# Another issue order in the step loops of all five engines of an attention and int8 feed-forward kernel

## The chip, the cores and the metric

One core of a Trainium2 chip runs the whole program. The metric is the device time of one execution in microseconds, as the median of several runs. The engines are TensorE (PE; its weight loads are shown apart as PEld), VectorE (DVE), ScalarE (ACT), GpSimd (POOL) and SyncE (SP, which issues most DMAs).

## What is computed

Tokens `x` of 4 sequences, 512 tokens each, 256 features. One attention block with 32 query heads and 8 key/value heads of width 64, rotary positions and a causal mask, then an int8 feed-forward layer, each on a layer norm and each added to the residual:

```python
h = _layernorm(x)
q, k, v = h @ Wq, h @ Wk, h @ Wv          # 32, 8, 8 heads of 64
q, k = apply_rope(q, pos), apply_rope(k, pos)
attn = softmax(where(causal, q @ k.T / 8, min))
x = x + (attn @ v) @ Wo
q8, scale = per_token_quant_int8(_layernorm(x))
x = x + float16((q8 @ weight.T) * scale * w_scale + bias)
```

## The kernel before

The work runs in 32 steps, `s` from 0 to 31: one step is one sequence (`s // 8`) with one key/value head and its four query heads. Every engine has a loop over `s` with its own hand-written order of small functions; an engine executes its list strictly in that order, and semaphores tie the lists together. So a function that has to wait holds up everything behind it on its engine.

A step has four query tiles `v` of 128 tokens, handled in the order of their index in the sequence 0, 3, 2, 1, so with 1, 4, 3 and 2 blocks of keys, ten blocks `t` in all. The main chain is this:

- PE `scores(s, a)`, L719 and L720: eleven groups `a` in three PSUM banks `s_bank`. Group 0 holds tile 0 with all heads, groups 1 to 4 are tile 1 (512 keys, one head each), 5 to 8 tile 2 (384 keys), 9 and 10 tile 3 (two heads each, 256 keys). A group waits until the exponentials of three groups earlier have emptied its bank.
- DVE `maxima(s, a)`, L1368 and L1376, then ACT `exponentials(s, v, h)`, L1035, into five slots of `prob`. `exponentials(s, 2, ...)` needs the slots that `turn(s, 0)` to `turn(s, 2)` have read.
- PE `turn(s, t)`, L740, transposes a block into one of two banks `t_bank`; ACT `keep_probT`, L1048, and DVE `keep_probT_low`, L1356, split it into two float16 halves; PE `attend(s, t)`, L756, sums values into `o_bank`.
- DVE `invert_sums`, L1388, and `normalise_output`, L1399; PE `turn_output(s, v)`, L807, into the one bank `ot_bank`; ACT `keep_oT`, L1061, and DVE `keep_oT_low`, L1410; PE `out_product(s, v)`, L623, into the one bank `x_bank`; DVE `add_product`, L1420. The last tile of step `s - 1` is finished in step `s`.

Beside it the queries of the next steps are made. PE `project(s + 2, j)` and, in even steps, `project_keys(s + 2)` (L623, into `x_bank`); ACT `keep_raw`, L967, and `keep_raw_keys`, L977; SP `swap_halves` (L305) and `swap_key_halves` (L315), four DMAs each; POOL `rotate_first`, `rotate_second`, `rotate_sum` (L441, L447, L455) and the same for keys (L462, L469, L477); ACT `keep_high`, L996 (written to `wv`); POOL `keep_low`, L493; SP `place_queries` (L339 for the high half, L343 for the low half) into `qT`, which `scores(s + 1, 0)` waits for. POOL also splits the next projection weights (L423, L427) and loads others (L394).

In steps 11 to 14, 19 to 22 and 27 to 30 one tile of the sequence that is done goes through the feed-forward layer: PE `turn_quant`, L782 (in `ot_bank`), DVE `keep_quant`, L1456, PE `ffn_product`, L796 (in `x_bank`), DVE `scale_product`, L1466. Steps 8, 16 and 24 add layer-norm statistics on DVE.

## Time and profile before

| | |
|---|---|
| median of 3 runs | 790.52 us (788.55 to 790.67) |
| the profiled execution: its own time | 787.56 us |
| its span, first to last instruction | 785.7 us |
| busy: PE, PEld, DVE, ACT, POOL | 94%, 82%, 81%, 79%, 73% |
| granted TensorE clock | 0.993 of full speed |
| DMA | 90.97 MB, 116 GB/s |

A busy share counts the time in which an instruction of the engine is shown as running. Matmuls overlap, and their ends are modelled, so the distance between the starts of two neighbours says more of PE than the length of one.

### The profile page before, as it was taken

How to read it: one execution, taken by the hardware profiler on the slowest of the kernel's cores; microseconds unless marked ns; L12 is line 12 of the kernel's file. 1: busy time of each engine (PE TensorE's matmuls, PEld its weight loads, DVE VectorE, ACT ScalarE, POOL GpSimd, SP SyncE). 2: the span in 40 equal slices, each digit the busy share in tenths (PEclk: the TensorE clock that was granted, in tenths of full speed). 3: DMA queues.
4: the chain of work that ended last, by engine and by line, in shares of the span. 5: the costliest groups of instructions: out<-in, count | busy, mean ns of one | idle time of the engine just before them, and what ended most of it. 6: DMA issues, size and time to landing. Idle time of an engine off the chain costs nothing.

```text
span 785.7 us, 23151 instructions
## 1 busy us (share of the span) xinstructions
PE 740.3 (94%) x7974; PEld 645.0 (82%) x7974; DVE 634.8 (81%) x1641; ACT 623.6 (79%) x1733; POOL 570.3 (73%) x524
## 2 busy tenths in 40 slices
PE   4899999999999999999999999999999999999893
PEld 3678898888888888888888888888888888888772
DVE  6767788877888888887788888878788888887887
ACT  4688888887877798788778887888788778887873
POOL 4558868787768886887886887878786898686402
PEclk9999999999999999999999999999999999999997
DMA  8346545555555554554654454455544555354300
GB/s 271 67 115 148 136 104 134 120 130 122 123 121 128 117 116 100 124 123 103 144 125 105 109 126 109 115 124 127 119 113 109 124 131 124 83 122 99 92 2 27
DMA packets 56994, 90.97 MB, mean 116 GB/s; under 512 B 12592, under 2 KB 19248, under 8 KB 56880
## 3 DMA queue, kind: packets, MB, share of 16 engines
q1 hardware_dynamic: 53808, 79.02, 43.9%
q0 software_dynamic: 3072, 10.49, 5.2%
q8 instruction: 65, 1.06, 0.6%
q14 instruction: 49, 0.40, 0.2%
HBM read 16.06 MB, written 2.10 MB: 23 GB/s over the span
## 4 chain that ended last, share of the span: by engine, by line
PE 66%; ACT 12%; DVE 9%; issue 6%; DMA 3%; SPq 2%; POOL 1%; ACTq 0%; POOLq 0%; DVEq 0%
PE x_bank L623 21%; PE t_bank L740 15%; PE o_bank L756 11%; ACT prob L1035 8%; PE s_bank L719 7%; PE s_bank L720 6%; DVE probT L1356 3%; PE ot_bank L807 3%; DVE neg_max L1368 2%; PE t_bank L623 2%; DMA qT<-wv 2%; PE s_bank L725 2%; SPq L305 1%; DVE o_norm L1399 1%; DMA prob<-in_w_value 1%
## 5 line engine op out<-in xcount | busy, mean ns | idle before, releaser
L1035 ACT ACTIVATE prob<-s_bank,neg_max 128x384 f32<-128x384 f32 (+3 forms) x512 | 266.9, 532 | 62.6 <-DVE neg_max L1376 32.8
L1356 DVE SCALAR_TENSOR_TENSOR probT<-t_bank,probT 128x512 f16<-128x512 f32 x320 | 215.8, 683 | 28.2 <-ACT probT L1048 27.3
L1048 ACT ACTIVATE probT<-t_bank 128x512 f16<-128x512 f32 x320 | 189.0, 602 | 38.0 <-PE t_bank L740 35.6
L740 PE MATMUL t_bank<-ident,prob 128*128 128x128 f32 x1280 | 198.7, 278 | 6.6 <-ACT prob L1035 4.0
L719 PE MATMUL s_bank<-kT,qT 128*128 128x384 f32 (+3 forms) x512 | 175.9, 359 | 7.2 <-ACT prob L1035 6.0
L493 POOL TENSOR_TENSOR wv<-raw,wv 128x512 fp32r<-128x512 f32 x62 | 79.5, 1283 | 118.6 <-ACT wv L996 118.6
L740 PEld LDWEIGHTS t_bank<-ident,prob 128*128 128x128 f32 x1280 | 142.6, 141 | 27.4 <-ACT prob L1035 11.5
L1376 DVE CUSTOM_DVE_ANT_0 s_bank<-s_bank,mask_row 128x512 f32<-128x512 f32 (+1 forms) x256 | 156.1, 641 | 3.9 <-PE s_bank L720 0.4
L720 PE MATMUL s_bank<-kT,qT 128*128 128x384 f32 (+3 forms) x512 | 156.8, 322 | 0.0
L756 PE MATMUL o_bank<-value,probT 128*128 128x64 f16 x3840 | 138.5, 193 | 0.0
L756 PEld LDWEIGHTS o_bank<-value,probT 128*128 128x128 f16 x3840 | 131.4, 98 | 6.0
L623 PE MATMUL x_bank<-xT,wg 128*128 128x512 f32 x468 | 126.1, 404 | 1.0 <-DVE xT L1271 1.0
L623 PE MATMUL x_bank<-wo,oT 128*128 128x256 f32 x768 | 119.8, 291 | 1.4 <-DVE oT L1410 1.4
L719 PEld LDWEIGHTS s_bank<-kT,qT 128*128 128x128 f32 x512 | 96.7, 189 | 27.8 <-ACT prob L1035 14.0
L623 PEld LDWEIGHTS x_bank<-wo,oT 128*128 128x128 f32 x768 | 101.3, 189 | 7.9 <-DVE oT L1410 5.1
L1035 ACT ACTIVATION_READ_ACCUMULATOR prob<-s_bank,neg_max 128x1 f32 x512 | 107.1, 209 | 0.0
L1368 DVE TENSOR_REDUCE neg_max<-s_bank 128x2 f32<-128x512 f32 (+1 forms) x96 | 65.8, 686 | 44.9 <-PE s_bank L725 43.3
L720 PEld LDWEIGHTS s_bank<-kT,qT 128*128 128x128 f32 x512 | 97.4, 190 | 2.9
L623 PEld LDWEIGHTS x_bank<-xT,wg 128*128 128x128 f32 x468 | 83.0, 188 | 15.7 <-POOL wg L427 1.4
L455 POOL TENSOR_TENSOR raw<-raw,swp 128x512 f32<-128x512 f32 x64 | 82.3, 1286 | 13.4 <-DVE raw L1287 6.5
L447 POOL TENSOR_TENSOR swp<-swp,sin 128x512 f32<-128x512 f32 x64 | 82.6, 1290 | 8.9 <-DMA swp<-raw 8.3
L1061 ACT ACTIVATE oT<-ot_bank,pow_rows 128x256 fp32r<-128x256 f32 x128 | 60.8, 475 | 27.1 <-PE ot_bank L807 26.7
(125 smaller groups left out, 986.9 us busy)
## 6 DMA issues: line engine op xcount, KB each, us to landing
qT<-wv SPq DMA_DIRECT2D x248, 128.0 KB, 2.4
swp<-raw SPq DMA_DIRECT2D x320, 64.0 KB, 2.1
kT<-key_pair SPq DMA_DIRECT2D x128, 128.0 KB, 2.4
wg_raw<-in_w_group POOLq DMA_DIRECT2D x16, 384.0 KB, 4.8
wg_raw<-in_w_group POOLq DMA_DIRECT2D x16, 256.0 KB, 3.7
resid<-in_x SPq DMA_DIRECT2D x4, 512.0 KB, 8.6
out<-resid SPq DMA_DIRECT2D x16, 128.0 KB, 2.0
wo_stage<-in_w_out SPq DMA_DIRECT2D x4, 256.0 KB, 3.8
```

The lines of the kernel that those rows point to most:

```text
L447: nc.gpsimd.tensor_tensor(swp[j][:, :], swp[j][:, :], sin[:, :], ALU.mult).then_inc(rope_second, 1)
L455: nc.gpsimd.tensor_tensor(raw[j][:, :], raw[j][:, :], swp[j][:, :], ALU.add).then_inc(rope_done, 1)
L623: last = nc.tensor.matmul(out_ap, left(a, k), right(b, k), start=(k == 0 and (a, b) == (HI, HI)), stop=(k == n - 1 and (a, b) == (LO, HI)))
L719: nc.tensor.matmul(bank, q, kT[s % 2][:, HI, 0:n], start=(at == 0), stop=False, skip_group_check=True)
L720: last = nc.tensor.matmul(bank, q, kT[s % 2][:, LO, 0:n], start=False, stop=(len(heads) == 1), skip_group_check=True)
L740: last = nc.tensor.transpose(t_bank[B % TURN_BANKS][:, h * P:(h + 1) * P], prob[:, B % PROBS, h, :], ident[:, :])
L756: last = nc.tensor.matmul(o_bank[:, h * HEAD_DIM:(h + 1) * HEAD_DIM], probT[B % TURNED][:, a, h, :], value[:, c, b * Q_TILES + k, g * HEAD ...
L1035: nc.scalar.activation(prob[:, slot:slot + blocks, h, :], s_bank[G % SCORE_BANKS][:, at * n:(at + 1) * n].rearrange("p (k n) -> p k n", n= ...
L1048: nc.scalar.activation(turned_half[B % TURNED][HI], t_bank[B % TURN_BANKS][:, :], ACT.Copy, scale=PROB_SCALE).then_inc(probT_hi, 1)
L1356: nc.vector.scalar_tensor_tensor(out=turned_half[B % TURNED][LO], in0=t_bank[B % TURN_BANKS][:, :], scalar=PROB_SCALE, in1=turned_half[B % ...
L1368: nc.vector.tensor_reduce(neg_max[:, s % 2, u:u + len(heads)], s_bank[G % SCORE_BANKS][:, 0:len(heads) * n].rearrange("p (h n) -> p h n", ...
L1376: nc.vector.tensor_tensor_reduce(bank, bank, mask_row[:, SEQ - n:SEQ], -1.0, UNBOUNDED, ALU.add, ALU.min, neg_max[:, s % 2, u:u + 1]).then ...
```

## The change

Only the order of the calls in the five step loops is different. No function, tile, buffer or transfer is added or taken away. The core of the diff:

```diff
@@ SP
                 place_queries(s + 1, 0)
+                if s % 2 == 0:
+                    load_wo(s + 2)
+                    load_wo(s + 3)
+                place_queries(s + 1, 1)
                 swap_halves(s + 2, 0)
-                place_queries(s + 1, 1)
...
+                swap_halves(s + 2, 1)
                 for f in biased_tiles(s - 1):
                     store_tile(f)
                 place_keys(s + 2)
-                swap_halves(s + 2, 1)
-                if s % 2 == 0:
-                    load_wo(s + 2)
-                    load_wo(s + 3)
...
@@ POOL
-                keep_low(s + 1, 0)
                 rotate_first(s + 1, 1)
                 rotate_second(s + 1, 1)
+                keep_low(s + 1, 0)
                 rotate_sum(s + 1, 1)
                 rotate_keys_first(s + 2)
+                keep_low(s + 1, 1)
                 rotate_keys_second(s + 2)
+                rotate_keys_sum(s + 2)
...
                 rotate_second(s + 2, 0)
                 rotate_first(s + 2, 0)
+                load_group_weights(s + 5)
...
@@ PE
                 scores(s, 4)
-                scores(s, 5)
                 project_keys(s + 2)
                 turn_output(s - 1, 3)
+                scores(s, 5)
                 scores(s, 6)
+                attend(s, 0)
                 turn(s, 1)
-                attend(s, 0)
                 turn(s, 2)
+                scores(s, 7)
+                turn_quant(done_tile(s))
                 out_product(s - 1, 3)
-                turn_quant(done_tile(s))
-                scores(s, 7)
+                scores(s, 8)
                 turn(s, 3)
-                scores(s, 8)
+                turn_output(s, 0)
+                scores(s, 9)
                 ffn_product(done_tile(s))
-                scores(s, 9)
-                turn_output(s, 0)
+                attend(s, 1)
                 turn(s, 4)
+                scores(s, 10)
+                attend(s, 2)
                 project(s + 2, 0)
-                scores(s, 10)
...
+                scores(s + 1, 0)
                 turn_output(s, 2)
-                scores(s + 1, 0)
@@ ACT
                 exponentials(s, 1, 3)
-                keep_high(s + 1, 0)
+                keep_raw_keys(s + 2)
                 keep_oT(s - 1, 3)
-                keep_raw_keys(s + 2)
                 keep_probT(s, 1)
+                exponentials(s, 2, 0)
                 keep_probT(s, 2)
-                exponentials(s, 2, 0)
                 exponentials(s, 2, 1)
+                keep_high(s + 1, 0)
                 exponentials(s, 2, 2)
+                keep_oT(s, 0)
                 keep_probT(s, 3)
+                exponentials(s, 2, 3)
                 keep_probT(s, 4)
-                exponentials(s, 2, 3)
+                exponentials(s, 3, 0)
+                keep_high(s + 1, 1)
                 keep_raw(s + 2, 0)
...
@@ DVE
                 maxima(s, 4)
+                keep_probT_low(s, 0)
                 maxima(s, 5)
-                keep_probT_low(s, 0)
-                keep_oT_low(s - 1, 3)
                 maxima(s, 6)
                 invert_sums(s, 0)
+                keep_oT_low(s - 1, 3)
+                normalise_output(s, 0)
                 keep_probT_low(s, 1)
+                keep_quant(done_tile(s))
+                maxima(s, 7)
                 add_product(s - 1, 3)
-                normalise_output(s, 0)
                 keep_probT_low(s, 2)
-                keep_quant(done_tile(s))
-                maxima(s, 7)
...
```

On ACT, step 19, from the second exponential of tile 1 to the exponentials of tile 2; before, then now (`wv<-raw0` is `keep_high(20, 0)`, `oT` is `keep_oT(18, 3)`, `4x128` and `3x128` are the tiles with four and three blocks):

```order
L1048 ACTIVATE probT2<-t_bank0 128x512
L1035 ACTIVATE prob,row_sum<-s_bank2,neg_max 128x4x128
L1035 ACTIVATE prob,row_sum<-s_bank0,neg_max 128x4x128
L996 ACTIVATE wv<-raw0 128x512
L1061 ACTIVATE oT<-ot_bank,pow_rows 128x256
L1048 ACTIVATE probT3<-t_bank1 128x512
L1048 ACTIVATE probT0<-t_bank0 128x512
L1035 ACTIVATE prob,row_sum<-s_bank1,neg_max 128x3x128
L1035 ACTIVATE prob,row_sum<-s_bank2,neg_max 128x3x128
L1035 ACTIVATE prob,row_sum<-s_bank0,neg_max 128x3x128
```

```order
L1048 ACTIVATE probT2<-t_bank0 128x512
L1035 ACTIVATE prob,row_sum<-s_bank2,neg_max 128x4x128
L1035 ACTIVATE prob,row_sum<-s_bank0,neg_max 128x4x128
L1061 ACTIVATE oT<-ot_bank,pow_rows 128x256
L1048 ACTIVATE probT3<-t_bank1 128x512
L1035 ACTIVATE prob,row_sum<-s_bank1,neg_max 128x3x128
L1048 ACTIVATE probT0<-t_bank0 128x512
L1035 ACTIVATE prob,row_sum<-s_bank2,neg_max 128x3x128
L996 ACTIVATE wv<-raw0 128x512
L1035 ACTIVATE prob,row_sum<-s_bank0,neg_max 128x3x128
```

`keep_high(20, 0)` has moved behind two exponentials of tile 2, and the first of these stands ahead of the second `keep_probT`.

On PE, step 19, from `scores(19, 6)` to `scores(19, 8)`; before, then now (`x_bank<-wo,oT` is `out_product(18, 3)`, `ident_b,value` is `turn_quant`, 64 columns are `attend`):

```order
L719 MATMUL s_bank2<-kT1,qT1 128x384
L720 MATMUL s_bank2<-kT1,qT1 128x384
L740 MATMUL t_bank1<-ident,prob 128x128 x4
L756 MATMUL o_bank<-value,probT2 128x64 x12
L740 MATMUL t_bank0<-ident,prob 128x128 x4
L623 MATMUL x_bank<-wo,oT 128x256 x6
L782 MATMUL ot_bank<-ident_b,value 128x128 x2
L719 MATMUL s_bank0<-kT1,qT1 128x384
L720 MATMUL s_bank0<-kT1,qT1 128x384
L740 MATMUL t_bank1<-ident,prob 128x128 x4
L719 MATMUL s_bank1<-kT1,qT1 128x384
L720 MATMUL s_bank1<-kT1,qT1 128x384
```

```order
L719 MATMUL s_bank2<-kT1,qT1 128x384
L720 MATMUL s_bank2<-kT1,qT1 128x384
L756 MATMUL o_bank<-value,probT2 128x64 x12
L740 MATMUL t_bank1<-ident,prob 128x128 x4
L740 MATMUL t_bank0<-ident,prob 128x128 x4
L719 MATMUL s_bank0<-kT1,qT1 128x384
L720 MATMUL s_bank0<-kT1,qT1 128x384
L782 MATMUL ot_bank<-ident_b,value 128x128 x2
L623 MATMUL x_bank<-wo,oT 128x256 x6
L719 MATMUL s_bank1<-kT1,qT1 128x384
L720 MATMUL s_bank1<-kT1,qT1 128x384
L740 MATMUL t_bank1<-ident,prob 128x128 x4
```

`attend(19, 0)` stands ahead of the two transposes, and `out_product(18, 3)` and `turn_quant` have changed places and follow `scores(19, 7)`.

On SP, one odd step in the middle of the program, from `place_queries(s + 1, 0)` to `place_keys`; before, then now (`qT0` is `place_queries`, `swp0` and `swp1` are `swap_halves(s + 2, 0)` and `(s + 2, 1)`, `kT1` is `place_keys`):

```order
L339 DMA qT0<-wv 64x512 x2
L343 DMA qT0<-wv 64x512 x2
L305 DMA swp0<-raw0 32x512 x4
L339 DMA qT0<-wv 64x512 x2
L343 DMA qT0<-wv 64x512 x2
L327 DMA kT1<-key_pair 64x512 x4
L305 DMA swp1<-raw1 32x512 x4
```

```order
L339 DMA qT0<-wv 64x512 x2
L343 DMA qT0<-wv 64x512 x2
L339 DMA qT0<-wv 64x512 x2
L343 DMA qT0<-wv 64x512 x2
L305 DMA swp0<-raw0 32x512 x4
L305 DMA swp1<-raw1 32x512 x4
L327 DMA kT1<-key_pair 64x512 x4
```

The second pair of queries is placed before the next swap instead of behind it, and the second swap comes before the keys.

## Rows read from the trace of the kernel before

**Rows 1.** The page: PE's busy time, and the chain that ended last by engine.

```profile
PE 740.3 (94%) x7974; PEld 645.0 (82%) x7974; DVE 634.8 (81%) x1641; ACT 623.6 (79%) x1733; POOL 570.3 (73%) x524
...
PE 66%; ACT 12%; DVE 9%; issue 6%; DMA 3%; SPq 2%; POOL 1%; ACTq 0%; POOLq 0%; DVEq 0%
```

**Rows 2.** Timeline of DVE, `maxima(s, 0)` of steps 1, 19, 20, 31: start, length in us.

```profile
74.01 0.69 DVE L1368 TENSOR_REDUCE neg_max<-s_bank 128x4 f32<-128x512 f32 x1 [1.46 <-PE s_bank L725]
...
477.59 0.69 DVE L1368 TENSOR_REDUCE neg_max<-s_bank 128x4 f32<-128x512 f32 x1 [1.75 <-PE s_bank L725]
...
500.21 0.69 DVE L1368 TENSOR_REDUCE neg_max<-s_bank 128x4 f32<-128x512 f32 x1 [0.71 <-PE s_bank L725]
...
747.06 0.69 DVE L1368 TENSOR_REDUCE neg_max<-s_bank 128x4 f32<-128x512 f32 x1 [0.91 <-PE s_bank L725]
```

**Rows 3.** Waits, whole span: engine, tile, line, releaser: total us, times, longest us.

```profile
POOL wv L493 <- ACT wv L996: 118.6, 59, 6.6
...
PE s_bank L719 <- ACT prob L1035: 6.0, 18, 0.6
...
PE x_bank L796 <- DVE value L1456: 3.9, 12, 0.3
...
PE s_bank L719 <- DMA qT<-wv: 0.9, 3, 0.4
```

**Rows 4.** Timeline of PE in step 19 (brackets: idle before, and its releaser).

```profile
482.40 0.44 PE L719 MATMUL s_bank<-kT,qT 128*128 128x384 f32 x1 [0.32 <-ACT prob L1035]
...
483.18 0.66 PE L740 MATMUL t_bank<-ident,prob 128*128 128x128 f32 x4 [0.16 <-ACT prob L1035]
483.67 0.51 PE L756 MATMUL o_bank<-value,probT 128*128 128x64 f16 x12
484.02 0.64 PE L740 MATMUL t_bank<-ident,prob 128*128 128x128 f32 x4
484.58 0.97 PE L623 MATMUL x_bank<-wo,oT 128*128 128x256 f32 x6
...
485.49 0.42 PE L719 MATMUL s_bank<-kT,qT 128*128 128x384 f32 x1
...
487.20 0.39 PE L796 MATMUL x_bank<-fwT,value 128*128 128x256 bf16 x2 [0.32 <-DVE value L1456]
487.35 0.36 PE L719 MATMUL s_bank<-kT,qT 128*128 128x256 f32 x1
...
488.25 0.60 PE L740 MATMUL t_bank<-ident,prob 128*128 128x128 f32 x4
```

**Rows 5.** Timeline of ACT in the same stretch.

```profile
483.02 0.62 ACT L996 ACTIVATE wv<-raw 128x512 fp32r<-128x512 f32 x1
483.55 0.46 ACT L1061 ACTIVATE oT<-ot_bank,pow_rows 128x256 fp32r<-128x256 f32 x1
...
484.69 0.60 ACT L1048 ACTIVATE probT<-t_bank 128x512 f16<-128x512 f32 x1 [0.20 <-PE t_bank L740]
485.19 0.58 ACT L1035 ACTIVATE prob<-s_bank,neg_max 128x384 f32<-128x384 f32 x1
...
487.71 0.58 ACT L1035 ACTIVATE prob<-s_bank,neg_max 128x384 f32<-128x384 f32 x1 [1.29 <-DVE neg_max L1376]
```

**Rows 6.** Timeline of DVE in the same stretch.

```profile
484.04 0.48 DVE L1410 SCALAR_TENSOR_TENSOR oT<-ot_bank,pow_rows,oT 128x256 fp32r<-128x256 f32 x1 [0.67 <-ACT oT L1061]
...
486.86 0.28 DVE L1456 TENSOR_SCALAR value<-ot_bank 128x256 bf16<-128x256 bf16 x1
```

**Rows 7.** The chain of waits at the end of step 14: start, length, what.

```profile
378.68 0.54 SPq L305
...
384.32 2.72 DMA qT<-wv
```

**Rows 8.** The page: POOL's rotary sum, and the swap's DMAs with their time to landing.

```profile
L455 POOL TENSOR_TENSOR raw<-raw,swp 128x512 f32<-128x512 f32 x64 | 82.3, 1286 | 13.4 <-DVE raw L1287 6.5
...
swp<-raw SPq DMA_DIRECT2D x320, 64.0 KB, 2.1
```

86 lines of the change are left out of this document (39 added, 47 removed).

## The prediction

> **What bounds the kernel now.** I read the page first. PE is busy for 740.3 us of the span, the other engines for 73 to 81%, and the chain that ended last is PE for 66% and ACT and DVE for 21% [rows 1]. So PE sets the pace, but in some stretch of each step the softmax chain over ACT and DVE sets it. Next I cut the span into steps by the first maximum of each, on DVE's timeline: steps 1 to 30 take from 74.01 to 747.06, 673.05 us or 22.4 us each, and step 19, an odd one with a feed-forward tile, 500.21 - 477.59 = 22.62 [rows 2]. What costs 0.1 us in every step costs 3 us in all. Then I read the waits of PE, because only time in which PE stands still can be won by an order: exponentials hold up the scores 18 times, `keep_quant` holds up `ffn_product` 12 times, and late queries hold up `scores(s + 1, 0)` 3 times [rows 3]. POOL waits for far longer, 118.6 us, always for `keep_high` [rows 3]; that costs nothing by itself, but it is room for other POOL work.
>
> Last I read one step closely. In step 19 the gaps of PE lie within five microseconds [rows 4]: before `scores(19, 6)` at 482.40 (0.32 shown), before `turn(19, 1)` at 483.18 (0.16 shown), about 0.2 before `out_product` at 484.58 (the four transposes before it begin at 484.02 and take about 0.4), and before `ffn_product` at 487.20 (0.32 shown). The shown gap understates the loss: a group of matmuls is drawn longer than its pace. The `attend` at 483.67 is 0.51 long, and yet the next group starts 0.35 later [rows 4], so the last 0.16 of a group lies beside the next one, and a stall is shown 0.16 too short. I add these 0.16 as an estimate; the other end is 0.
>
> **The change part by part.** Costs are set against the profiled execution, 787.56 us, whose span is 785.7; it lies 2.96 below the median of the runs, 790.52. No operation is added, so every term is a wait that goes, moves or comes.
>
> *The first third of odd steps.* ACT is the late one here: `keep_high` sits at 483.02 between the last exponential of tile 1 and `keep_oT` at 483.55, so it delays `keep_oT` by 0.53, and the second `keep_probT`, at 484.69, has waited for `turn(19, 2)` [rows 5]; the first exponential of tile 2 starts at 485.19. With `keep_high` gone from there, `keep_oT` runs at 483.02. On PE, `attend(s, 0)`, 0.35 long (483.67 to 484.02 [rows 4]), now stands in the gap before `turn(s, 1)`: scores(19, 6) at 482.40 needs about 0.5, attend ends near 483.25, `turn(s, 1)` starts there instead of at 483.18, and `turn(s, 2)` near 483.65 instead of 484.02. The exponential of tile 2 needs that transpose and one `keep_probT` of 0.50 (484.69 to 485.19 [rows 5]) instead of two, and starts near 484.45, 0.7 earlier. Then PE runs `scores(s, 7)`, some 0.44, where it waited before, and reaches `out_product` near 484.5. This needs the low half of `oT`; on DVE that came at 484.04 after a wait of 0.67 for ACT [rows 6], and would now come behind `maxima(s, 6)`, which cannot start before the scores of 482.40 end (about 482.9) and is followed by a reciprocal: about 0.7, so from 483.6 to 484.0 until near 484.5. So `out_product` starts when it did, but with `scores(s, 7)` behind it: 0.44 per odd step. The ends: nothing, if DVE is 0.4 later than this, and 0.97, if all three gaps close (0.48, 0.32 and 0.17 with the estimate above). I take 0.44, the length of what is moved into the gap. 15 odd steps: 6.6 us.
>
> *The feed-forward tile.* `ffn_product` waits for `keep_quant`, which DVE starts only at 486.86 [rows 6], behind the second `keep_probT_low`. Now `turn_quant` comes 0.8 earlier relative to `out_product`, `keep_quant` stands ahead of `maxima(s, 7)`, `add_product` and that `keep_probT_low`, and `ffn_product` comes after two more groups of PE work. The wait should go in all 12 steps: 0.32 shown, 0.48 with the late start; I take 0.45, 5.4 us. The lower end is 0.32 times 12, 3.8.
>
> *The placing of queries.* At the end of step 14 the chain runs from SP's issue of a swap (378.68) to the landing of the queries, 2.72 after 384.32 [rows 7]: SP issues `swap_halves(s + 2, 0)` ahead of `place_queries(s + 1, 1)`. In the new order the placing goes first. The waits are 0.9 in all [rows 3]; I take 0.9. Late in turn is the swap, whose reader `rotate_second(s + 2, 0)` on POOL comes at the end of the step; it needs four issues of 0.54 and 2.1 to land [rows 7, 8], and POOL has its waits of 118.6 us to take it in.
>
> *What is hidden, and by what.* `keep_high(s + 1, 0)` comes some 2.5 us later in the step. Behind it hang `keep_low`, the placing and `scores(s + 1, 0)` more than 8 us on; POOL fills its wait with the two rotary products that stood behind. `place_keys` and the loads of weights are wanted a step later. `turn_output(s, 2)` behind `scores(s + 1, 0)` moves 0.2 of PE from one step into the next, and nets to nothing.
>
> *What comes in.* In even steps `project_keys` stands ahead of `scores(s, 5)` and 6, so the scores come 1.4 later to DVE, and `keep_oT_low` behind them may now hold up `out_product`. No row shows it. The ends are nothing, and 0.35, the length of one `attend` that could cover no more; I take 0.1, near the lower end because `project_keys` gives ACT time to run ahead, and for 15 even steps 1.5 us.
>
> **Sum:** 6.6 + 5.4 + 0.9 - 1.5 = 11.4. 787.56 - 11.4 = 776.2 for the profiled execution, and 790.52 - 11.4 = 779.1 for the median of runs; I say **779**.
>
> **The rivals.** *All gaps close.* With ACT 0.7 ahead in tile 2, the gaps of 0.97 in 15 odd steps and 0.48 in 12 feed-forward steps go entirely: 14.6 + 5.8 + 0.9 = 21.3, which gives 769. For it speaks that ACT, DVE and POOL are busy for only 73 to 81%; against it that the wait at 482.40 is for a bank that an exponential of tile 1 empties, and nothing ahead of this exponential is moved.
>
> *The gap is one of banks.* The releaser of the 18 waits is the exponential that empties the bank [rows 3], so the order of other work might leave the stall as it is and only shift it to the next score group. Then the 6.6 fall away: 790.52 - 5.4 - 0.9 + 1.5 = 786. The Trainium skill says so too (Perfetto Trace Analysis, Identifying the Most-Contended Engine): the same gap repeating on the engine that should be full can mean too few buffers for the next tile, which an order does not cure. In this trace that fits the gap at 482.40, but not the one at 483.18, which waits for the exponentials as data; no run here has shown a fourth bank.
>
> *The wait moves to `out_product`.* If `keep_oT_low` is late by 0.35 in every step, 30 times 0.35 is 10.5, and 0.9 of the gain is left: 789.6, no change that can be told.
>
> *POOL takes over, slower.* `rotate_sum(s + 1, 1)` now stands behind `keep_low(s + 1, 0)`, which waits for `keep_high(s + 1, 0)`; and ACT's `keep_high(s + 1, 1)` waits for that sum. From the one `keep_high` to the other POOL needs two operations of 1.286 [rows 8], 2.6 us. ACT has in between three exponentials and two `keep_probT` of about 0.5 and one `keep_oT` of about 0.4 [rows 5], 2.9 us. The margin is 0.3. If POOL is x late at `keep_low`, ACT stands for x - 0.3 in each of 30 steps, with the transposes' copies behind it, and PE with it. From x = 0.68 on the gain is gone; with x = 1 it is 21 us: 800. Against it: a swap issued at the step's start needs about 2.2 for its issues and 2.1 to land [rows 7, 8], and the two rotary products 2.6, so POOL is ready some 7 us into the step, and `keep_high` comes at about 10.
>
> **How the numbers follow.** Forecast 0.50, all gaps 0.17, banks 0.10, moved wait 0.12, slower 0.11. A measurement of this kernel tells 0.3%, 2.4 us, from no change. Faster by more: 0.50 + 0.17 + 0.10 = 0.77; within: 0.12; slower: 0.11. The range reaches from 767, just under the case in which all gaps close, to 790, the moved wait; it leaves out the slower case and some 0.07 below.
>
> **What would show it.** Right: the waits of L796 for L1456 are gone, the exponential of tile 2 no longer waits 1.29 for its maximum (at 487.71 [rows 5]), POOL's 118.6 for L996 shrinks, and odd steps are 0.4 to 1 shorter while even ones stay. Wrong: a wait of `out_product` (L623) for L1410 in every step, or ACT at L996 waiting for POOL's L455, which would make the slower case. The sum fails as a whole if the even steps lose what the odd ones gain.

## The result: 760.84 us, 3.7% faster

The changed kernel takes 760.84 us (median of 4 runs, 760.56 to 761.44) where the kernel before takes 790.54 beside it; the ratio is 0.963 with an interval of 0.961 to 0.965. The prediction said 779.0 and a range of 767 to 790. The direction was right, the size was not: 29.7 us instead of 11.4, and the time lies 6 us below the range. The profiled execution is 760.56 us against 787.56, a difference of 27.0; the other 2.7 are there because the profiled run of before lay 2.98 below this median and that of after only 0.28. The sums below are made on the profiled executions; from first to last instruction they differ by 26.9.

The page of the changed kernel; it answers [rows 1]: PE's busy time and the chain that ended last, by engine.

```profile
PE 724.4 (95%) x7974; PEld 646.6 (85%) x7974; DVE 631.0 (83%) x1641; ACT 630.3 (83%) x1733; POOL 566.1 (75%) x524
...
PE 83%; ACT 7%; DVE 4%; issue 4%; POOL 1%; DMA 1%; SPq 0%; POOLq 0%; ACTq 0%; DVEq 0%
```

With the same 7974 matmul records PE is "busy" for 16 us less, so some of its busy time before was standing still. The chain is now PE for 83% where it was 66%.

Timeline of DVE in the changed kernel, `maxima(s, 0)` of steps 1, 19, 20 and 31; it answers [rows 2].

```profile
73.66 0.69 DVE L1368 TENSOR_REDUCE neg_max<-s_bank 128x4 f32<-128x512 f32 x1 [1.10 <-PE s_bank L725]
...
463.28 0.69 DVE L1368 TENSOR_REDUCE neg_max<-s_bank 128x4 f32<-128x512 f32 x1 [0.84 <-PE s_bank L725]
...
484.84 0.69 DVE L1368 TENSOR_REDUCE neg_max<-s_bank 128x4 f32<-128x512 f32 x1 [0.60 <-PE s_bank L725]
...
721.68 0.69 DVE L1368 TENSOR_REDUCE neg_max<-s_bank 128x4 f32<-128x512 f32 x1
```

Steps 1 to 30 take 648.02 us instead of 673.05, and step 19 takes 21.56 instead of 22.62. Differences of these starts, step by step, give the whole account (before, after, and what it comes to):

| what | before | after | us in sum |
|---|---|---|---|
| odd step, plain | 21.83 | 21.24 | 15 x 0.59 = 8.9 |
| even step, plain (14 without the last) | 22.12 | 21.89 | 14 x 0.23 = 3.2 |
| what a feed-forward tile adds | 0.77 | 0.33 | 11 x 0.45 = 4.9 |
| what statistics add (steps 8, 16, 24) | 0.77 | 0.07 | 3 x 0.70 = 2.1 |
| irregular steps, above all 4 to 7, 11, 14, 18 | | | 3.5 |
| step 30, which makes no queries | 21.58 | 19.15 | 2.4 |
| ahead of step 1, and behind step 30 | | | 1.9 |

Waits of the changed kernel over the whole span (engine, tile, line, releaser: total, times, longest); they answer [rows 3].

```profile
POOL wv L493 <- ACT wv L996: 66.1, 47, 5.3
...
PE s_bank L719 <- ACT prob L1035: 8.9, 19, 0.6
```

In the step loop, the waits of PE's L796 for `keep_quant` and of L719 for queries have gone; the wait of the scores for the exponentials has not: 8.9 us in 19 places, where it was 6.0 in 18 by the brackets.

Timeline of PE in step 19 of the changed kernel, the stretch of [rows 4].

```profile
467.09 0.38 PE L807 MATMUL ot_bank<-ident,o_norm 128*128 128x128 f32 x2
467.22 0.43 PE L719 MATMUL s_bank<-kT,qT 128*128 128x384 f32 x1
467.49 0.34 PE L720 MATMUL s_bank<-kT,qT 128*128 128x384 f32 x1
468.29 0.44 PE L719 MATMUL s_bank<-kT,qT 128*128 128x384 f32 x1 [0.46 <-ACT prob L1035]
468.57 0.34 PE L720 MATMUL s_bank<-kT,qT 128*128 128x384 f32 x1
468.75 0.52 PE L756 MATMUL o_bank<-value,probT 128*128 128x64 f16 x12
469.11 1.07 PE L740 MATMUL t_bank<-ident,prob 128*128 128x128 f32 x8
469.93 0.42 PE L719 MATMUL s_bank<-kT,qT 128*128 128x384 f32 x1
...
470.47 0.95 PE L623 MATMUL x_bank<-wo,oT 128*128 128x256 f32 x6
471.25 0.34 PE L719 MATMUL s_bank<-kT,qT 128*128 128x384 f32 x1
...
472.86 0.38 PE L796 MATMUL x_bank<-fwT,value 128*128 128x256 bf16 x2
```

One bracket is left, at `scores(19, 6)`, and it is larger than before (0.46 for 0.32). Counted from start to start, this group comes 0.80 behind the matmul at 467.49, whose pace is 0.18 (468.57 to 468.75), so it stands for 0.62. Before, it came 0.70 behind `turn_output(18, 3)` (481.70 to 482.40), whose pace is 0.13 (467.09 to 467.22), so it stood for 0.57: the stall has hardly grown. The row of before, ahead of [rows 4]:

```profile
481.70 0.38 PE L807 MATMUL ot_bank<-ident,o_norm 128*128 128x128 f32 x2
```

From `scores(19, 6)` to `ffn_product` PE needs 4.57 us (468.29 to 472.86) where it needed 4.80 (482.40 to 487.20 [rows 4]), and it does two more groups in that time, `turn_output(19, 0)` and `scores(19, 9)`, 0.82 together (472.04 to 472.86). 0.23 and 0.82 come within 0.01 of the 1.06 by which the step is shorter, but the rest is not unchanged: up to `scores(19, 6)` the step is 0.20 longer (5.01 for 4.81), as `turn_output(18, 2)` now lies in it, and behind `ffn_product` 0.21 shorter beside the 0.82.

Timeline of ACT in the same stretch, which answers [rows 5]: `keep_oT` follows the last exponential of tile 1, and `keep_high` comes at 471.88, behind two exponentials of tile 2.

```profile
468.13 0.68 ACT L1035 ACTIVATE prob<-s_bank,neg_max 128x512 f32<-128x512 f32 x1
...
468.80 0.47 ACT L1061 ACTIVATE oT<-ot_bank,pow_rows 128x256 fp32r<-128x256 f32 x1
469.78 0.60 ACT L1048 ACTIVATE probT<-t_bank 128x512 f16<-128x512 f32 x1 [0.51 <-PE t_bank L740]
470.28 0.58 ACT L1035 ACTIVATE prob<-s_bank,neg_max 128x384 f32<-128x384 f32 x1
...
471.88 0.64 ACT L996 ACTIVATE wv<-raw 128x512 fp32r<-128x512 f32 x1
```

### The profile page after: what moved, and what is told of

It reads as the page before. It is cut to its first block, busy times and chain, and to the rows that moved or that the text cites. A ratio compares the mean times of both kernels' runs of the same rounds, so it can differ in the third digit from the quotient of the medians.

```text
span 758.8 us, 23151 instructions
## 1 busy us (share of the span) xinstructions
PE 724.4 (95%) x7974; PEld 646.6 (85%) x7974; DVE 631.0 (83%) x1641; ACT 630.3 (83%) x1733; POOL 566.1 (75%) x524
## 3 DMA queue, kind: packets, MB, share of 16 engines
q8 instruction: 65, 1.06, 0.6%
## 4 chain that ended last, share of the span: by engine, by line
PE 83%; ACT 7%; DVE 4%; issue 4%; POOL 1%; DMA 1%; SPq 0%; POOLq 0%; ACTq 0%; DVEq 0%
PE x_bank L623 25%; PE t_bank L740 18%; PE o_bank L756 14%; PE s_bank L719 9%; PE s_bank L720 8%; ACT prob L1035 4%; PE ot_bank L807 3%; PE s_bank L725 2%; PE t_bank L623 2%; ACT probT L1048 1%; DVE neg_max L1368 1%; DMA prob<-in_w_value 1%; DVE s_bank L1376 0%; ACT probT L936 0%; DVE value L1261 0%
## 5 line engine op out<-in xcount | busy, mean ns | idle before, releaser
L1035 ACT ACTIVATE prob<-s_bank,neg_max 128x384 f32<-128x384 f32 (+3 forms) x512 | 269.9, 531 | 3.3 <-DVE neg_max L1376 1.4
L1048 ACT ACTIVATE probT<-t_bank 128x512 f16<-128x512 f32 x320 | 192.1, 600 | 41.8 <-PE t_bank L740 39.3
L740 PE MATMUL t_bank<-ident,prob 128*128 128x128 f32 x1280 | 193.2, 278 | 0.0
L719 PE MATMUL s_bank<-kT,qT 128*128 128x384 f32 (+3 forms) x512 | 174.6, 356 | 8.9 <-ACT prob L1035 8.9
L1376 DVE CUSTOM_DVE_ANT_0 s_bank<-s_bank,mask_row 128x512 f32<-128x512 f32 (+1 forms) x256 | 156.1, 640 | 12.5 <-PE s_bank L720 12.5
L756 PE MATMUL o_bank<-value,probT 128*128 128x64 f16 x3840 | 155.0, 193 | 0.2 <-DVE probT L1356 0.2
L756 PEld LDWEIGHTS o_bank<-value,probT 128*128 128x128 f16 x3840 | 139.3, 98 | 15.9 <-DVE probT L1356 9.2
L493 POOL TENSOR_TENSOR wv<-raw,wv 128x512 fp32r<-128x512 f32 x62 | 79.2, 1278 | 66.1 <-ACT wv L996 66.1
L623 PE MATMUL x_bank<-xT,wg 128*128 128x512 f32 x468 | 127.2, 407 | 1.0 <-DVE xT L1271 1.0
L623 PE MATMUL x_bank<-wo,oT 128*128 128x256 f32 x768 | 117.9, 289 | 1.3 <-DVE oT L1410 1.3
L719 PEld LDWEIGHTS s_bank<-kT,qT 128*128 128x128 f32 x512 | 97.0, 189 | 18.2 <-ACT prob L1035 15.0
L623 PEld LDWEIGHTS x_bank<-wo,oT 128*128 128x128 f32 x768 | 102.2, 188 | 4.7 <-DVE oT L1410 1.7
L623 PEld LDWEIGHTS x_bank<-xT,wg 128*128 128x128 f32 x468 | 84.0, 190 | 16.9 <-POOL wg L427 1.4
L455 POOL TENSOR_TENSOR raw<-raw,swp 128x512 f32<-128x512 f32 x64 | 82.2, 1284 | 7.2 <-DVE raw L1287 6.0
L441 POOL TENSOR_TENSOR raw<-raw,cos 128x512 f32<-128x512 f32 x62 | 79.6, 1283 | 8.8 <-DMA swp<-raw 8.8
```

The costliest lines, as they stand in the source:

```text
L441: nc.gpsimd.tensor_tensor(raw[j][:, :], raw[j][:, :], cos[:, :], ALU.mult).then_inc(rope_first, 1)
L455: nc.gpsimd.tensor_tensor(raw[j][:, :], raw[j][:, :], swp[j][:, :], ALU.add).then_inc(rope_done, 1)
L623: last = nc.tensor.matmul(out_ap, left(a, k), right(b, k), start=(k == 0 and (a, b) == (HI, HI)), stop=(k == n - 1 and (a, b) == (LO, HI)))
L719: nc.tensor.matmul(bank, q, kT[s % 2][:, HI, 0:n], start=(at == 0), stop=False, skip_group_check=True)
L740: last = nc.tensor.transpose(t_bank[B % TURN_BANKS][:, h * P:(h + 1) * P], prob[:, B % PROBS, h, :], ident[:, :])
L756: last = nc.tensor.matmul(o_bank[:, h * HEAD_DIM:(h + 1) * HEAD_DIM], probT[B % TURNED][:, a, h, :], value[:, c, b * Q_TILES + k, g * HEAD ...
```

## Experiments

The changed kernel ran again twice beside them, on other chips: 761.69 (ratio 0.966, 0.964 to 0.967) and 761.58 (0.966, 0.964 to 0.967). Differences to it below are differences of medians against 761.6; by the ratios, since the runs were made on several chips, none of them is more than 0.9 us different.

### One part alone, on the kernel before

**SP's new order** (all of SP's loop from the diff):

```diff
                 place_queries(s + 1, 0)
...
+                place_queries(s + 1, 1)
                 swap_halves(s + 2, 0)
-                place_queries(s + 1, 1)
...
+                swap_halves(s + 2, 1)
...
                 place_keys(s + 2)
-                swap_halves(s + 2, 1)
...
```

> The kernel before with SP's new order alone: queries are placed before the next swap is issued. By the prediction the late queries cost 0.9 us in 3 steps, so the time falls by about 1 us. By the new theory a stall hides beside the drawn length of the matmul ahead of it: between turn_output(s, 2) and the first score matmul of the next step 11 steps of before are above the pace of 0.14 us, by 3.3 us in all, so it falls by about 3.3. If SP's order matters only with the other engines' orders: 0.

Measured 785.33 against 787.49, ratio 0.996 (0.995 to 0.998): 2.2 us by the medians, 1.9 to 3.9 by the interval, so 3.3 is inside and 1 is not. The gain lies in steps 4 to 7, 11, 14 and 18, 0.3 to 0.6 each and 3.0 together; in the profiled execution step 2 gave 0.9 of it back. The kernel before shows why its waits named only 0.9. Its timeline of PE at the end of step 18, `turn_output(18, 2)` and `scores(19, 0)`:

```profile
475.71 0.38 PE L807 MATMUL ot_bank<-ident,o_norm 128*128 128x128 f32 x2
476.24 0.30 PE L719 MATMUL s_bank<-kT,qT 128*128 128x128 f32 x1
```

The scores start 0.53 behind the transposes, which need 0.13 to the next start where nothing waits (467.09 to 467.22 above). That is a stall of 0.40; no bracket of PE shows it, since a drawn length of 0.38 covers most of it. The weight loads do show it. PEld, the same place:

```profile
476.21 0.19 PEld L719 LDWEIGHTS s_bank<-kT,qT 128*128 128x128 f32 x1 [0.36 <-issue]
```

Over the step loop there are 11 such stalls with 3.3 us in sum. In sp_only the scores start 0.13 to 0.14 behind these transposes in every step but the last.

This holds beyond the queries: a load has a row of its own, and its idle time is not covered by a matmul's drawn length. Waits of PEld in the kernel before:

```profile
PEld x_bank L796 <- DVE value L1456: 7.7, 12, 0.6
...
PEld x_bank L623 <- DVE oT L1410: 5.1, 21, 1.4
```

PE's own waits give the first as 3.9 us [rows 3], and of the second they show 2 of the 21.

**`keep_quant` first** (DVE):

```diff
                 normalise_output(s, 0)
+                keep_quant(done_tile(s))
                 keep_probT_low(s, 2)
...
-                keep_quant(done_tile(s))
                 maxima(s, 7)
```

> The kernel before with one line moved on DVE: keep_quant ahead of keep_probT_low(s, 2) instead of behind it, so 0.6 us earlier. By the shown idle time ffn_product gains 12 times 0.32, 3.9 us; by the prediction 12 times 0.45, 5.4; by the starts alone (0.66 before it where 0.17 is the pace) 12 times 0.49, 5.9. A rival: the step is paced by the softmax chain behind it, and less than 2 us come out.

Measured 787.93 against 787.49, ratio 1.001 (1.000 to 1.002): nothing. PE in this kernel, the `project(s + 2, 0)` behind `ffn_product`:

```profile
668.60 1.17 PE L623 MATMUL x_bank<-xT,wg 128*128 128x512 f32 x4 [0.31 <-DVE value L1466]
```

The wait for `keep_quant` is gone, and the next user of `x_bank` waits 0.31 for `scale_product` instead.

**Another attend ahead of a transpose** (PE):

```diff
+                attend(s, 5)
                 turn(s, 7)
-                attend(s, 5)
```

> The kernel before with one pair changed on PE: attend(s, 5) ahead of turn(s, 7). Behind turn_output(s, 1) the starts show 7.3 us of stall in 30 steps before and 3.2 after. If the order of this pair is the cause, the time falls by about 4 us. If the cause is that DVE's keep_probT_low(s, 5) comes late, which both of the pair wait for, it stays within 1 us.

Measured 785.35 against 787.49, ratio 0.998 (0.997 to 0.999): 2.1 us, between the theory's 4 and the rival's 1. The regular steps are at most 0.06 shorter; the rest lies in steps with late queries, and why these lose less here is not shown.

**The first third of the step:**

```diff
 PE              scores(s, 6)
+                attend(s, 0)
                 turn(s, 1)
-                attend(s, 0)
                 turn(s, 2)
+                scores(s, 7)
                 out_product(s - 1, 3)
                 turn_quant(done_tile(s))
-                scores(s, 7)
...
 ACT             exponentials(s, 1, 3)
-                keep_high(s + 1, 0)
                 keep_oT(s - 1, 3)
...
+                exponentials(s, 2, 0)
                 keep_probT(s, 2)
-                exponentials(s, 2, 0)
                 exponentials(s, 2, 1)
+                keep_high(s + 1, 0)
 POOL
-                keep_low(s + 1, 0)
                 rotate_first(s + 1, 1)
                 rotate_second(s + 1, 1)
+                keep_low(s + 1, 0)
```

> The kernel before with the first third of the step alone in a new order: on PE attend(s, 0) ahead of turn(s, 1) and scores(s, 7) ahead of out_product(s - 1, 3), on ACT keep_high(s + 1, 0) behind two exponentials of tile 2 and the first of these ahead of the second keep_probT, on POOL two rotary products ahead of keep_low(s + 1, 0). The prediction's first term: odd steps 0.44 shorter, even ones up to 0.1 longer, 6.6 - 1.5 = 5 us in sum. The accounting from the two traces: odd plain steps 0.59 and even ones 0.24 shorter, 12 us in sum. Rival (this third gains only with the rest of the new order, above all SP's, which places the second queries too late in the old one): 0 to 3 us, or slower.

Measured 799.5, ratio 1.014 (1.012 to 1.016): 10.9 us slower, the rival's "slower". PE in step 23 of this kernel, `attend(23, 0)`:

```profile
582.30 0.52 PE L756 MATMUL o_bank<-value,probT 128*128 128x64 f16 x12 [0.41 <-DVE probT L1356]
```

In odd steps the attend was moved into the gap, and there it waits for `keep_probT_low(s, 0)`, which DVE still runs behind `maxima(s, 5)`. DVE's order in the diff puts it ahead. That is not all: even steps are some 0.35 longer too, without this wait. In those with a tile `ffn_product` waits longer for `keep_quant` (7.8 us in the 12 steps, 3.9 before); in even plain ones no single wait stands out.

**The feed-forward part with both its waits:** `keep_quant` as above, and

```diff
 PE              turn_output(s, 0)
+                attend(s, 1)
                 turn(s, 4)
-                project(s + 2, 0)
                 scores(s, 10)
+                attend(s, 2)
+                project(s + 2, 0)
                 turn(s, 5)
-                attend(s, 1)
-                attend(s, 2)
 ACT
-                keep_raw(s + 2, 0)
                 keep_oT(s, 0)
                 exponentials(s, 3, 0)
+                keep_raw(s + 2, 0)
```

> The kernel before with the feed-forward part alone: keep_quant ahead of keep_probT_low(s, 2), as in the run quant_first, and in addition project(s + 2, 0) behind attend(s, 1), scores(s, 10) and attend(s, 2) on PE, with keep_raw(s + 2, 0) behind the first exponential of tile 3 on ACT. Theory: quant_first won nothing because project(s + 2, 0) then waited for scale_product, so with that wait gone too the feed-forward steps are 0.45 shorter, 5.4 us in sum. Rival: the wait moves once more, to the bank of scores(s, 10) or to the exponentials of tile 3, and the time is that of the kernel before.

Measured 807.97, ratio 1.024 (1.021 to 1.027): 19.4 us slower, which neither theory had. PE in step 23, `turn(23, 7)`:

```profile
603.74 0.63 PE L740 MATMUL t_bank<-ident,prob 128*128 128x128 f32 x4 [0.44 <-DVE probT L1356]
```

Two attends that stood between the transposes are used up earlier, and a transpose waits for its bank, 13.7 us in 32 places; with it the waits for late queries have grown to 9.6 us in 16 places, from 0.9 in 3. In the changed kernel `attend(s, 5)` stands in front of this transpose. In attend5 that exchange gained next to nothing in regular steps. `turn(23, 7)` starts 0.47 behind `turn_output(23, 1)` in the kernel before and 0.82 here; in attend5 `attend(23, 5)`, in its place, still starts 0.37 behind it.

### One part put back, in the changed kernel

**Whole engines.** SP's old order:

> The changed kernel with SP's old order. Theory: the last queries land later than the faster steps need them, and the swap for rotate_first(s + 1, 1), which POOL now reads first, is issued behind place_keys, so more is lost than the 3.3 us that the late queries cost before: 5 to 15 us slower than the changed kernel (766 to 776). Rival: POOL and the queries have room, 0 to 1 us (761).

Measured 795.52, ratio 1.010 (1.008 to 1.011): 34 us above the changed kernel, more than twice what was expected, since the queries are now late in nearly every step. Waits of PE there:

```profile
PE s_bank L719 <- DMA qT<-wv: 24.2, 30, 1.6
```

POOL's old order:

> The changed kernel with POOL's old order: keep_low(s + 1, 0) first, which now waits for the later keep_high, then the two products and the sum. The sum then ends four POOL operations, 5.1 us, behind keep_high, where ACT has 2.9 us of other work before it needs it. Theory: ACT stands for about 2 us in each of 30 steps, PE with it: 30 to 60 us slower than the changed kernel (790 to 820). Rival: the room in ACT and PE takes most of it in: under 10 us.

Measured 835.74, ratio 1.061 (1.058 to 1.064), 74 us above. A wait of that kernel:

```profile
ACT wv L996 <- POOL raw L455: 71.6, 31, 2.3
```

This is the loop of the prediction's slower rival: POOL waits for `keep_high`, its sum stands behind, and ACT waits for the sum, 2.3 us in every step. The steps do not all lose that: plain ones from 8 on lose 1.8 to 3.1, those with a tile 1.5, and steps 0 to 7 together 33 of the 74 us. In the changed kernel ACT has no wait for the sum. What keeps the loop open there is probably the two rotary products ahead of `keep_low`; other calls of POOL went back with them here, so this run does not show them alone to be the cause. PE's old order:

> The changed kernel with PE's old order. If the gain comes from ACT, DVE, POOL and SP being ready earlier, most of it stays: 765 to 770. If it comes from PE having other work where it waited, it goes: 780 to 790. By the prediction's terms (0.44 for scores(s, 7) in odd steps, part of the wait of ffn_product) it loses 7 to 10: 768 to 771.

Measured 802.24, ratio 1.018 (1.016 to 1.020), 41 us above, far beyond every expectation. Regular steps are 22.2 and 22.6, those with a tile 23.6 and 24.0. Waits of PE there, which name a third of the 41 us:

```profile
PE x_bank L623 <- DVE value L1466: 6.7, 11, 0.6
PE x_bank L623 <- DVE oT L1410: 6.6, 33, 1.1
```

**`keep_high` back** on ACT:

```diff
+                keep_high(s + 1, 0)
                 keep_raw_keys(s + 2)
                 keep_oT(s - 1, 3)
...
                 exponentials(s, 2, 1)
-                keep_high(s + 1, 0)
```

> The changed kernel with one line moved back on ACT: keep_high(s + 1, 0) ahead of keep_raw_keys and keep_oT(s - 1, 3) instead of behind exponentials(s, 2, 1). Theory: in odd steps turn_quant, out_product and the exponentials of tile 2 come 0.5 later, and PE has nothing to put there: 15 odd steps by 0.3 to 0.5, 4.5 to 7.5 us slower than the changed kernel (765 to 768). Even steps are covered by project_keys. Rival: PE's new order alone makes the gain: within 1 us (761).

Measured 768.58, ratio 0.975 (0.973 to 0.977): 7.0 us, as the theory said, but not where it said. Plain odd steps from 7 on lose 0.03, those with a tile 0.1; steps 10, 18 and 26 lose 1.03 or a little more, 8, 16 and 24 lose 0.45, and 1, 3 and 5 lose 0.4. ACT in step 10, then PE:

```profile
276.62 0.63 ACT L996 ACTIVATE wv<-raw 128x512 fp32r<-128x512 f32 x1 [1.06 <-POOL raw L455]
...
277.63 0.47 ACT L1061 ACTIVATE oT<-ot_bank,pow_rows 128x256 fp32r<-128x256 f32 x1
```

```profile
278.67 0.39 PE L623 MATMUL x_bank<-wo,oT 128*128 128x256 f32 x1 [0.83 <-DVE oT L1410]
```

`keep_high` waits 1.06 for POOL's sum, `keep_oT` stands behind it, and `out_product` waits for its low half. So 3.1 of the 7.0 us are room for POOL. In steps 8, 16 and 24 `out_product` waits too, but `keep_high` does not, so there the later place is time for `keep_oT`; in the plain odd steps from 7 on, where the theory had it, it is worth next to nothing.

**The three terms of the prediction, each put back on PE.** `out_product` ahead of `scores(s, 7)`:

```diff
                 turn(s, 2)
-                scores(s, 7)
                 turn_quant(done_tile(s))
                 out_product(s - 1, 3)
+                scores(s, 7)
                 scores(s, 8)
```

> The changed kernel with one group put back on PE: turn_quant and out_product(s - 1, 3) ahead of scores(s, 7) again. The prediction's term (scores(s, 7) fills a wait for keep_oT_low that otherwise stands there): 0.44 in 15 odd steps, 6.6 us, so 768 us. Smaller, from the trace of the kernel before, where the stall ahead of out_product was 3.6 us in 19 steps, with 0.09 of pace in 31 steps: 764 to 767 us. Rival (keep_oT is early enough in the new order of ACT that nothing waits): 761 to 763 us.

Measured 768.68, ratio 0.974 (0.973 to 0.976): 7.1 us, near the sum that the prediction's term gives, but spread otherwise: 0.14 in odd plain steps, 0.20 in even ones, 0.2 to 0.3 in those with a tile, so that more than half of it comes from even steps, which the term did not count. PE and PEld of this kernel in step 26, an even one:

```profile
626.89 1.07 PE L740 MATMUL t_bank<-ident,prob 128*128 128x128 f32 x8
627.97 0.98 PE L623 MATMUL x_bank<-wo,oT 128*128 128x256 f32 x6
```

```profile
627.97 0.77 PEld L623 LDWEIGHTS x_bank<-wo,oT 128*128 128x128 f32 x6 [0.25 <-DVE oT L1410]
```

`out_product` starts 1.08 behind the two transposes, where `scores(19, 7)` starts 0.82 behind them (469.11 to 469.93 above): 0.26 of stall, again with no bracket on PE, but with one on PEld that names `keep_oT_low`; on DVE that ends at 627.91, right ahead of it. So the new order of DVE does make `keep_oT_low` late in even steps too, as the prediction feared, and `scores(s, 7)` covers it. Without that cover even plain steps are 22.11 to 22.13 long, where they were 22.12 before the change.

`turn(s, 1)` ahead of `attend(s, 0)`:

```diff
                 scores(s, 6)
-                attend(s, 0)
                 turn(s, 1)
+                attend(s, 0)
                 turn(s, 2)
```

> The changed kernel with one exchange put back on PE: turn(s, 1) ahead of attend(s, 0) again. Theory: attend(s, 0) fills the wait for the exponentials of tile 1, so turn(s, 1) waits 0.3 in 15 odd steps again, and even steps do not change: 765 us. Rival (ACT sets this stretch, and the same time is lost or won a little later): 761 to 762 us.

Measured 767.7, ratio 0.974 (0.972 to 0.975): 6.1 us. Odd plain steps are 0.28 longer, even plain ones as they were, and those with a tile 0.1 to 0.4 longer. PE in step 23: the matmul at 561.53 has 0.38 to the next start instead of 0.18.

```profile
561.53 0.34 PE L720 MATMUL s_bank<-kT,qT 128*128 128x384 f32 x1
561.91 0.66 PE L740 MATMUL t_bank<-ident,prob 128*128 128x128 f32 x4
```

`project(s + 2, 0)` ahead of `scores(s, 10)`:

```diff
                 turn(s, 4)
+                project(s + 2, 0)
                 scores(s, 10)
                 attend(s, 2)
-                project(s + 2, 0)
```

> The changed kernel with project(s + 2, 0) back ahead of scores(s, 10) and attend(s, 2) on PE. Theory: then it waits for scale_product, as in quant_first (0.31 to 0.48 in each of 12 feed-forward steps), 3.7 to 5.8 us, and nothing changes in the other steps: 765 to 767 us. Rival (scale_product is early enough in the new order): 761 to 763 us.

Measured 765.59, ratio 0.971 (0.969 to 0.972): 4.0 us. Steps with a tile are 0.44 longer, the others 0.04 shorter. PE in step 20:

```profile
497.97 0.47 PE L623 MATMUL x_bank<-xT,wg 128*128 128x512 f32 x1 [0.25 <-DVE value L1466]
```

It is the wait of quant_first. The feed-forward term needs both moves: `keep_quant` ahead, and the next user of the bank behind.

### The stall that is left in odd steps

Three orders that might have closed the 0.62 ahead of `scores(s, 6)`. First PE alone, at the end of even steps:

```diff
+                if s % 2 == 0: scores(s + 1, 0)
                 project(s + 2, 1)
-                scores(s + 1, 0)
+                if s % 2 == 1: scores(s + 1, 0)
```

> The changed kernel with one more change on PE, in even steps alone: scores(s + 1, 0) ahead of project(s + 2, 1). In the changed kernel scores(s, 6) of odd steps still starts 0.8 us behind scores(s, 5), where the pace is 0.17; 10 us in 16 odd steps. The softmax chain of an odd step then starts 1.47 us earlier and PE has the projection to run beside it. Theory: the wait goes, 6 to 10 us faster than the changed kernel (751 to 755). Rival: the queries or DVE's copies land too late for the earlier scores, and the wait moves there: within 2 us (759 to 763).

Measured 764.71, ratio 0.970 (0.968 to 0.972), 3.1 us above the changed kernel. The stall shrinks by 0.08, and yet an even and an odd step together are 0.24 longer. 0.09 of that lies at the first matmul of `scores(19, 0)`, which takes 0.15 to the next start behind a transpose (464.67 to 464.82) and 0.06 behind `project` in the changed kernel (462.01 to 462.07); where the rest lies is open.

Then the queues of ACT and DVE with it, also in even steps alone: `keep_raw` and `keep_oT` behind the next step's first exponentials (and `scores(s + 1, 3)` ahead of `out_product(s, 2)`):

```diff
 ACT
-                keep_raw(s + 2, 1)
-                keep_oT(s, 2)
                 exponentials(s + 1, 0, h)
+                keep_raw(s + 2, 1)
+                keep_oT(s, 2)
 DVE
-                keep_oT_low(s, 2)
...
                 maxima(s + 1, 1)
+                keep_oT_low(s, 2)
```

> The changed kernel with another order at the end of even steps: PE runs scores(s + 1, 0) ahead of project(s + 2, 1), and scores(s + 1, 3) ahead of out_product(s, 2); ACT runs keep_raw(s + 2, 1) and keep_oT(s, 2) behind the four exponentials of the next step's tile 0, which in the run scores_first still stood behind keep_raw; DVE runs keep_oT_low(s, 2) behind maxima(s + 1, 1). Theory (the stall of 0.6 ahead of scores(s, 6) in odd steps is there because ACT and DVE are started too late, not because there are three banks): it closes in part, 0.3 to 0.6 in 15 odd steps, less 0.2 of pace in 15 even ones as in scores_first: 755 to 759 us. Rival (banks): the stall stays, 764 us. Slower rival: out_product(s, 2) waits for the later keep_oT, 768 us or more.

Measured 780.29, ratio 0.989 (0.987 to 0.991): the slower rival. PE in step 23:

```profile
567.65 0.98 PE L623 MATMUL x_bank<-wo,oT 128*128 128x256 f32 x6 [0.26 <-DVE oT L1420]
...
570.95 0.44 PE L719 MATMUL s_bank<-kT,qT 128*128 128x384 f32 x1 [0.68 <-ACT prob L1041]
```

`out_product(22, 2)` waits as feared, and the stall at `scores(23, 6)` has grown from 0.46 shown to 0.68. Last, a copy moved out of the way of the exponential that empties the bank, in odd steps (DVE's copies, not shown, follow):

```diff
 ACT
-                keep_probT(s, 0)
                 exponentials(s, 1, 2)
                 exponentials(s, 1, 3)
+                keep_probT(s, 0)
 PE              scores(s, 6)
-                attend(s, 0)
                 turn(s, 1)
+                scores(s, 7)
                 turn(s, 2)
-                scores(s, 7)
+                attend(s, 0)
```

> The changed kernel with another order in odd steps: ACT runs keep_probT(s, 0) behind exponentials(s, 1, 3) instead of ahead of exponentials(s, 1, 2), PE runs turn(s, 1), scores(s, 7), turn(s, 2) and attend(s, 0) in this order behind scores(s, 6), DVE follows. Theory (the stall of 0.6 that is left ahead of scores(s, 6) in each odd step is made by ACT's order, since 0.5 of copying stands ahead of the exponential that empties the bank): up to 0.5 shorter in 15 odd steps, 753 us. Rival (three banks are too few, the stall moves to the next group or to turn(s, 2)): 759 to 763 us. Slower rival: attend(s, 0) and with it normalise_output(s, 0) are too late, 0.4 longer in each odd step, 767 us.

Measured 772.44, ratio 0.979 (0.978 to 0.981), 10.8 above. ACT, DVE and PE in step 23:

```profile
563.75 0.69 ACT L1041 ACTIVATE prob<-s_bank,neg_max 128x512 f32<-128x512 f32 x1 [0.47 <-DVE neg_max L1385]
```

```profile
562.30 0.42 DVE L1429 TENSOR_TENSOR resid<-x_bank,resid 128x256 f32<-128x256 f32 x1
562.64 0.41 DVE L1408 SCALAR_TENSOR_TENSOR o_norm<-o_bank,row_inv 128x256 f32<-128x256 f32 x1
562.97 0.69 DVE L1385 CUSTOM_DVE_ANT_0 s_bank<-s_bank,mask_row 128x512 f32<-128x512 f32 x1
```

```profile
564.58 0.44 PE L719 MATMUL s_bank<-kT,qT 128*128 128x384 f32 x1 [0.46 <-ACT prob L1041]
...
566.56 0.63 PE L740 MATMUL t_bank<-ident,prob 128*128 128x128 f32 x4 [0.30 <-DVE probT L1365]
```

With the copy gone the exponential waits for its maximum instead, which stands behind two other operations on DVE, and starts 4.17 behind `maxima(23, 0)`, where it started 4.18 behind it in the changed kernel. The stall is 0.46 as it was, and a new wait comes behind it; odd steps are 0.73 longer. So two queues end here at nearly the same time, and shortening one moves nothing. A fourth bank was not tried, so whether banks would cure it stays open.

**A mixed place for `project(s + 2, 0)`:** in the steps without a tile ahead of `scores(s, 10)`, in the others as in the changed kernel.

```diff
                 turn(s, 4)
+                if done_tile(s) is None: project(s + 2, 0)
                 scores(s, 10)
                 attend(s, 2)
-                project(s + 2, 0)
+                if done_tile(s) is not None: project(s + 2, 0)
```

> The changed kernel, with project(s + 2, 0) ahead of scores(s, 10) only in the steps without a feed-forward tile, and behind attend(s, 2) in the others. Theory (the place of project costs 0.04 of pace where nothing waits for scale_product): 18 steps of 0.04, 0.7 us less than the changed kernel on this chip. Rival: the 0.04 belongs to the chip of that run, and the two are equal within 0.3 us.

Measured 760.71 against 761.58 on the same chip; ratios to before 0.965 (0.963 to 0.966) and 0.966 (0.964 to 0.967). The 0.04 to 0.05 per plain step is there, but the sum cannot be told from no change. The two repeats of the changed kernel came out as expected:

> The changed kernel once more, so that the kernels of this series have it on their own chip. Every theory: 760.8 us, within 0.3%.

> The changed kernel on the chip of project_mixed. Every theory: 761 us, within 0.3%.

## Why the prediction was right in direction and wrong in size

**Its two large terms were nearly right in size.** Odd steps 6.6 forecast, 8.9 measured (0.59 instead of 0.44, within its ends of 0 and 0.97); the feed-forward tile 5.4 forecast for 12, 4.9 measured for 11, with a twelfth in step 30. In the rows of step 19 the first mechanism is there: `out_product` starts 2.18 behind `scores(19, 6)` in both kernels, and now has `scores(19, 7)` ahead of it. Its price was not: put back, `scores(s, 7)` costs 0.14 in an odd plain step instead of 0.44, and `attend(s, 0)`, which the prediction gave no share of its own, 0.28; for the other 0.17 of the 0.59 there is no run. That undoing `scores(s, 7)` costs 7.1 us in all, so near to 6.6, is luck. Two more details were wrong. The later `keep_high`, by which the prediction saw `keep_oT` gain 0.53 in odd steps, is worth 0.03 in a plain one from step 7 on and most in steps where `keep_high` waits for POOL; and the feed-forward wait does not go with an earlier `keep_quant` alone, but only when `project` also comes later, which the prediction did not price.

**The step that failed is the reading of the waits.** "Only time in which PE stands still can be won", and it took that time from the brackets and three classes of wait. The rest of the account, 13.1 of 26.9 us, was forecast as 0.9 - 1.5, and 0.45 for the tile of step 30:

- *Queries*, 0.9 forecast, about 3.3 measured: 11 stalls beside drawn lengths, of which PE's waits showed 3. The prediction had noticed that a bracket is too short, and corrected only brackets that were there; PEld's rows were not read.
- *Even steps*, 1.5 lost forecast, 3.2 won. The feared wait of `out_product` exists (product_back, 0.26), but the same `scores(s, 7)` that was counted for odd steps covers it in even ones. The 0.23 itself has no single row: from step 10 before to step 10 now the spacing of several groups shrinks by 0.06 to 0.10 each, and that of others grows by up to 0.08. Some of it is waiting that PE's rows cover: PEld idles 0.26 ahead of `scores(10, 9)` (the row below) and 0.23 ahead of `turn(10, 7)` before, and at neither now. That this is the cause is read from rows; no run isolates the whole 0.23.
- *Statistics*, not forecast, 2.1: three stalls in each of three steps, in step 16 of 0.18, 0.22 and 0.35; the last is the row below. No run isolates them.
- *Step 30 and the ends*, some 0.5 forecast, 4.3 measured. Step 30 makes no projections, so its first third is that of an odd step and wins what odd steps with a tile win; and two waits further on, which other steps do not have so large, have gone. What else the ends won is open.

Timeline of PEld in step 10 and of PE in steps 16 and 30 of the kernel before, the waits that the last three points rest on:

```profile
283.85 0.19 PEld L719 LDWEIGHTS s_bank<-kT,qT 128*128 128x128 f32 x1 [0.26 <-ACT prob L1035]
...
427.19 0.63 PE L740 MATMUL t_bank<-ident,prob 128*128 128x128 f32 x4 [0.37 <-DVE probT L1356]
...
737.98 0.66 PE L740 MATMUL t_bank<-ident,prob 128*128 128x128 f32 x4 [0.65 <-ACT prob L1035]
...
745.50 0.44 PE L807 MATMUL ot_bank<-ident,o_norm 128*128 128x128 f32 x2 [0.71 <-DVE o_norm L1399]
```

None has a like in the changed kernel. They were in the trace to be read; the prediction read step 19 alone closely, and multiplied.

**The rivals.** *All gaps close* (769) was nearest, for a wrong reason: the gaps that it counted did not all close, and gaps that it did not count did. *Banks* (786) is not refuted for one gap: it repeats in every odd step and has not shrunk, 0.62 for 0.57 from start to start (the prediction took 0.48). What the prediction draws from the Trainium skill stands there in another section (Perfetto Trace Analysis, Optimization Strategy): a gap that keeps repeating on the engine that should be full can mean that there is not enough room for the next tile. That an order does not cure such a gap is the prediction's own addition. The trace is in line with the page for this gap, which stayed through the changed kernel and three more orders; but no run has a fourth bank, and the maximum that comes late on DVE (probT_late) would account for it as well. That the whole gain of odd steps would fall away with this gap did not come true: they won 0.59 with the gap still open. *The wait moves to `out_product`* and *POOL takes over* did not happen, and both were real: the first appears in product_back, keep_high_back and pe_back (L623 for L1410), the second in pool_back at 74 us. In the changed kernel ACT's L996 never waits for POOL's L455, so the margin that the prediction worked out as 0.3 was enough.

**The signs.** The waits of L796 went. The waits of exponentials for L1376 shrank from 32.8 us to 1.4, as the sign of 1.29 foretold. POOL's 118.6 fell to 66.1. "Even steps stay" was wrong, in the good direction.

## What to carry to other kernels

When the bound engine is drawn as busy for 94%, measure its stalls from start to start against the pace of the same group elsewhere, and read the idle time of its weight loads (PEld), over every kind of step, before pricing an order: the brackets of PE led to 11.4 of the 27.0 us here. And price an order of several engines as a whole. Parts of this one gained at most 2.2 us alone or cost up to 19, and the old order of SP, PE or POOL in the new whole cost 34 to 74 (those of ACT and DVE were not put back whole); a move that fills one gap needs the moves that keep its operands and its bank's next user from waiting.
